# Softmax division placed before a point's chunk work, and key norms taken from sums of products, in an eight-core token-mixing kernel

### What is the reference?

```python
# token part: one attention over the batch for each of the 64 patches
q, k, v = [einsum('bnf,nfd->bnd', flat, W) + b for W, b in ...]
scores = einsum('bnd,cnd->nbc', q, k) / sqrt(192)
attn = einsum('nbc,cnd->bnd', softmax(scores), v)
att = _ln(attn, ln_g, ln_b) + flat @ p1_w + p1_b
h = softmax(chain(att) + att @ p2_w + p2_b, axis=2)
# recurrent part: 12 heads of 64, the 64 patches are the time steps
xn = _ln(layernorm(h), ln_in_g, ln_in_b)
k, v, q = [xn @ W.T + 0.1 * _modifier(xn, ...) for W in (Wk, Wv, Wq)]
k, v, q = [_ln(each head of 64, g, b) for each of the three]
def step(M, kvq):
    out_t = M @ q_t
    kn = k_t / (norm(k_t) + 1e-06)
    pred = M @ kn
    M_new = M - outer(pred + lr * (pred - v_t), kn)
# then a gate, a residual, a small feed-forward net with a LayerNorm, a residual
```

### What does the change do?

Five things change. In each step VectorE divides the probabilities of the pair before the rounds of point 1, not after them. The squared norm of a key is no longer formed by squaring the finished, transposed key on ScalarE and summing on TensorE; it is put together as rs² Σ g² k² + 2 rs Σ g b k + Σ b² from the squares that exist already, from 12 more columns of the key projection, and from a constant. The factor of the norm is multiplied into the 16-wide matrix at its end, on VectorE, and not into a 64-wide mask on GpSimd. For the last chunk the norm, the grams of the keys and the matrix are placed at rounds 15 to 17, before the query's rounds. The two LayerNorms ahead of the projection and the softmax maximum take fewer operations.

```diff
-ALL = 3 * KD
+ALL = 3 * KD + HEADS
+COL = (0, KD + HEADS, 2 * KD + HEADS)
...
-                self.k_scale, self.kT, self.norm = (15, 16, 18) if last else (16, 17, 19)
+                self.k_scale, self.kT, self.k_sum, self.norm, self.rates = (15, 16, 15, 15, 17) if last else (16, 17, 18, 19, 22)
...
-                at, width = ((0, 512), (512, KD - 512))[n]
-                col = m * KD + at
+                at, width = ((0, 512), (512, KD - 512 + (HEADS if m == 0 else 0)))[n]
+                col = COL[m] + at
...
+            def last_grams(m, half, signal):
+
+                settled(pe)
+                for i in range(HH // 2 * half, HH // 2 * (half + 1)):
+                    for odd in range(2):
+                        for g in range(NG):
+                            rows, tokens = slice(64 * odd, 64 * odd + 64), slice(G * g, G * g + G)
+                            last = mm(PS[tokens, (4, 0)[m] + odd, i * G:(i + 1) * G], kT[rows, i, odd, 0, tokens], kT[rows, i, odd, m, tokens])
+                last.then_inc(S[signal], 1)
...
-                    project(rows_at(j, 0), 0, 0, "k_mm")
+                    pe.wait_ge(S["fold_b"], 2)
+                    project(rows_at(j, 0, KD + HEADS), 0, 0, "k_mm")
...
-                if r == rounds[j].norm:
-                    pe.wait_ge(S["ksq_ready"], j + 1)
-                    settled(pe)
-                    for i in range(HH):
-                        last = mm(PS[:, 5, NORM_AT + 2 * i:NORM_AT + 2 * i + 2], ksq[:, i * P:(i + 1) * P], head_ones)
-                    last.then_inc(S["norm_mm"], 1)
...
-                    pe.wait_ge(S["norm_copied"], j + 1)
...
+                if j == CHUNKS - 1 and r == 17:
+
+                    pe.wait_ge(S["kqT_ready"], 4 * j + 2)
+                    pe.wait_ge(S["kb_ready"], j + 1)
+                    for half in range(2):
+                        last_grams(0, half, "last_n_mm")
...
-                    if r > rounds[j].grams and j < CHUNKS - 1:
+                    for half in range(2):
+                        last_grams(1, half, "last_a_mm")
...
+                if m == 1:
+                    act.wait_ge(S["ksum_ready"], j + 1)
...
-                    if j < CHUNKS - 1:
-                        act.wait_ge(S["norm_copied"], j + 1)
...
-                    act.wait_ge(S["kqT_ready"], 4 * j + 2)
-                    for o in range(2):
-                        rows = slice(o * HD, o * HD + HD)
-                        last = act.activation(ksq[rows, :].rearrange("p (i t) -> p i t", i=HH), kT[rows, :, o, 0, :], ACT.Square)
-                    last.then_inc(S["ksq_ready"], 1)
...
-                    rp = rstd_parts
-                    pool.wait_ge(S["cvar_ready"], j + 1)
-                    add(rp[:, 0:1], cvar[:, 1:2], eps[:, 0:1], "c1")
                     pool.wait_ge(S["c1"], j + 1)
-                    power(rp[:, 1:2], rp[:, 0:1], root[:, 0:1], "c2")
-                    pool.wait_ge(S["c2"], j + 1)
-                    pool.tensor_tensor(rp[:, 2:3], rp[:, 1:2], rp[:, 1:2], ALU.mult).then_inc(S["c3"], 1)
-                    pool.wait_ge(S["c3"], j + 1)
-                    pool.tensor_tensor(rp[:, 3:4], rp[:, 2:3], cvar[:, 1:2], ALU.mult).then_inc(S["c4"], 1)
-                    pool.wait_ge(S["c4"], j + 1)
-                    add(rp[:, 4:5], rp[:, 3:4], eps[:, 0:1], "c5")
-                    pool.wait_ge(S["c5"], j + 1)
-                    power(rp[:, 5:6], rp[:, 4:5], root[:, 0:1], "crstd_ready")
+                    power(rstd_parts[:, 2:4], rstd_parts[:, 0:2], root[:, 0:2], "crstd_ready")
...
+                if r == rounds[j].norm:
+                    pool.wait_ge(S["knorm_ready"], j + 1)
+                    power(norm[:, 1, :], norm[:, 0, :], square_root, "n1")
...
-                if r == rounds[j].q_scale:
-                    pool.wait_ge(S["norm_copied"], j + 1)
-                    power(norm[:, 1, :], norm[:, 0, :], square_root, "n1")
-                    pool.wait_ge(S["rn_ready"], j + 1)
-                    pool.tensor_tensor(nmat, mask_n.unsqueeze(1).to_broadcast([P, HEADS, G]),
-                                       norm[:, 5, :].unsqueeze(2).to_broadcast([P, HEADS, G]), ALU.mult).then_inc(S["ns_ready"], 1)
...
+            def fold_norm(k):
+
+                rows = (P, AUG)[k]
+                if k == 0:
+                    dve.wait_ge(S["fold_ready"], 6)
+                    dve.wait_ge(S["cw_ready"], 6)
+                    dve.scalar_tensor_tensor(out=kn_fold[:, :], in0=kn_g, scalar=2.0, in1=kn_b, op0=ALU.mult, op1=ALU.mult)\
+                       .then_inc(S["kn_products"], 1)
+                    dve.wait_ge(S["kn_products"], 1)
+                need(dve, "fold_b", k)
+                dve.tensor_tensor(heads(sq[0:rows, :]), heads(cw[0:rows, k, 0:KD]),
+                                  kn_fold[0:rows, :].unsqueeze(1).to_broadcast([rows, HEADS, HD]), ALU.mult).then_inc(S["fold_a"], 1)
+                dve.wait_ge(S["fold_a"], k + 1)
+                dve.tensor_reduce(cw[0:rows, k, KD:KD + HEADS], heads(sq[0:rows, :]), AX, ALU.add).then_inc(S["fold_b"], 1)
+
+            def fold_gains():
+
+                dve.wait_ge(S["fold_b"], 2)
+                dve.tensor_tensor(kn_fold[:, :], kn_b, kn_b, ALU.mult).then_inc(S["kn_products"], 1)
+                dve.wait_ge(S["kn_products"], 2)
+                dve.tensor_reduce(kn_b_sum, kn_fold[:, :], AX, ALU.add).then_inc(S["kn_products"], 1)
+                dve.wait_ge(S["kn_products"], 3)
+                dve.scalar_tensor_tensor(out=kn_fold[:, :], in0=kn_g, scalar=float(HD), in1=kn_g, op0=ALU.mult, op1=ALU.mult)\
+                   .then_inc(S["kn_products"], 1)
...
+                if t == 8 and 1 <= point <= 2:
+                    fold_norm(point - 1)
+                if (t, point) == (8, 3):
+                    fold_gains()
...
+                    dve.wait_ge(S["bvar_ready"], j + 1)
+                    dve.scalar_tensor_tensor(out=bhat, in0=attn, scalar=bvar[:, 0:1], in1=tok_g[:, :], op0=ALU.subtract, op1=ALU.mult)\
+                       .then_inc(S["bhat_ready"], 1)
+                    dve.wait_ge(S["bhat_ready"], j + 1)
                     dve.wait_ge(S["brstd_ready"], j + 1)
-                    dve.wait_ge(S["bvar_ready"], j + 1)
-                    dve.tensor_scalar(bhat, attn, bvar[:, 0:1], brstd[:, 1:2], ALU.subtract, ALU.mult).then_inc(S["bhat_ready"], 1)
-                    dve.wait_ge(S["bhat_ready"], 2 * j + 1)
-                    dve.tensor_tensor(bhat, bhat, tok_g[:, :], ALU.mult).then_inc(S["bhat_ready"], 1)
-                    dve.wait_ge(S["bhat_ready"], 2 * j + 2)
                     dve.wait_ge(S["p1_mm"], j + 1)
-                    dve.tensor_tensor(att, PS[:, 4, ATT:2 * ATT], bhat, ALU.add).then_inc(S["att_ready"], 1)
+                    dve.scalar_tensor_tensor(out=att, in0=bhat, scalar=brstd[:, 1:2], in1=PS[:, 4, ATT:2 * ATT], op0=ALU.mult, op1=ALU.add)\
+                       .then_inc(S["att_ready"], 1)
...
-                    dve.tensor_reduce(zmax, PS[:, 5, 2 * P:2 * P + ATT], AX, ALU.max).then_inc(S["zmax_ready"], 1)
-                    dve.wait_ge(S["zmax_ready"], j + 1)
-                    dve.tensor_scalar(zneg, zmax, -1.0, None, ALU.mult).then_inc(S["zneg_ready"], 1)
+                    dve.tensor_reduce(zneg, PS[:, 5, 2 * P:2 * P + ATT], AX, ALU.max, negate=True).then_inc(S["zneg_ready"], 1)
...
+                    dve.wait_ge(S["cvar_ready"], j + 1)
+                    dve.tensor_scalar(rstd_parts[:, 0:1], cvar[:, 1:2], EPS, None, ALU.add)
+                    dve.tensor_scalar(rstd_parts[:, 1:2], cvar[:, 1:2], 1.0 + EPS, EPS * EPS, ALU.mult, ALU.add).then_inc(S["c1"], 1)
...
-                    dve.wait_ge(S["c2"], j + 1)
+                    dve.wait_ge(S["crstd_ready"], j + 1)
                     dve.wait_ge(S["cvar_ready"], j + 1)
-                    dve.tensor_scalar(xn, h[j % 2], cvar[:, 0:1], rstd_parts[:, 1:2], ALU.subtract, ALU.mult).then_inc(S["x_ready"], 1)
-                    dve.wait_ge(S["x_ready"], j + 1)
-                    dve.wait_ge(S["crstd_ready"], j + 1)
-                    dve.tensor_scalar(xh, xn, rstd_parts[:, 5:6], None, ALU.mult).then_inc(S["xh_ready"], 1)
+                    dve.tensor_scalar(xh, h[j % 2], cvar[:, 0:1], rstd_parts[:, 3:4], ALU.subtract, ALU.mult)
+                    dve.tensor_scalar(xn, h[j % 2], cvar[:, 0:1], rstd_parts[:, 2:3], ALU.subtract, ALU.mult).then_inc(S["xh_ready"], 1)
...
+                    dve.tensor_copy(norm[:, 1, :], rows_at(j, 0, KD + HEADS)[:, KD:]).then_inc(S["kb_ready"], 1)
+                if r == rounds[j].k_sum:
+
+                    dve.wait_ge(S["kn_products"], 4)
+                    dve.wait_ge(S["ssq_ready"], 3 * j + 1)
+                    dve.tensor_tensor(heads(sq), heads(sq), kn_fold[:, :].unsqueeze(1).to_broadcast([P, HEADS, HD]), ALU.mult)\
+                       .then_inc(S["kg_ready"], 1)
+                    dve.wait_ge(S["kg_ready"], j + 1)
```

(102 more changed lines are left out.)

2 lines of the change are left out of this document (removed).

### Where does the old version spend its time?

The page is one execution under the profiler, slowest core; times in us unless marked ns, Lnnn a source line. Parts: engine busy times, 40 slices in busy tenths (PEclk is TensorE's granted clock), DMA queues, the critical chain, the costliest instruction groups (busy, mean ns, idle before and its releaser), DMA issues.

```text
span 572.0 us, 9862 instructions; the slowest of 8 cores (550.5 to 572.0 us)
## 1 busy us (share of the span) xinstructions
PE 443.6 (78%) x3986; PEld 275.2 (48%) x3986; DVE 206.4 (36%) x504; ACT 132.4 (23%) x361; POOL 91.5 (16%) x169
## 2 busy tenths in 40 slices
PE   0462999949779699798749988896499989787674
PEld 0130777816435255344326444463264545665563
DVE  0010021014772123446222455542224556535672
ACT  0010110001122333121107422221074221254010
POOL 0000000002101112331101240401012414015301
PEclk9865999969879899798869998989599999999898
DMA  8999999999989999979986896988658960000010
GB/s 232 323 339 335 328 338 304 294 322 318 328 271 303 321 311 327 334 234 321 314 315 259 259 340 270 292 316 284 233 180 291 390 266 9 15 3 0 15 22 8
DMA packets 30131, 142.47 MB, mean 249 GB/s; under 512 B 14420, under 2 KB 16405, under 8 KB 21141
## 3 DMA queue, kind: packets, MB, share of 16 engines
q1 hardware_dynamic: 30086, 141.84, 75.4%
HBM read 140.65 MB, written 1.18 MB: 248 GB/s over the span
## 4 chain that ended last, share of the span: by engine, by line
PE 42%; DMA 23%; DVE 16%; SPq 7%; POOL 6%; issue 3%; ACT 2%; POOLq 0%; DVEq 0%; ACTq 0%
PE PS L387 37%; DMA xt<-in_x 20%; SPq L346 5%; POOL region L897 5%; PE PS L390 4%; DMA i_scratch<-region 2%; SPq L312 2%; DVE probs L1360 2%; DVE region L1147 1%; ACT region L767 1%; DVE region L1153 1%; DVE region L1244 1%; DVE region L1256 1%; DVE region L1133 1%; PE PS L612 1%
## 5 line engine op out<-in xcount | busy, mean ns | idle before, releaser
L387 PE MATMUL PS<-w_kv,xt 128*64 128x384 f32 x768 | 162.1, 549 | 74.7 <-DMA xt<-in_x 74.7
L387 PEld LDWEIGHTS PS<-w_kv,xt 128*64 128x64 f32 x768 | 51.2, 149 | 132.6 <-DMA xt<-in_x 76.6
L387 PE MATMUL PS<-region 64*64 64x64 f32 (+6 forms) x1256 | 84.1, 279 | 5.6 <-DVE region L1280 2.3
L387 PEld LDWEIGHTS PS<-region 64*64 64x64 f32 (+4 forms) x1256 | 74.5, 154 | 11.6 <-issue 9.2
L867 ACT ACTIVATE probs<-PS,nmax 32x64 f32<-32x64 f32 x64 | 19.5, 305 | 200.9 <-DVE nmax L1354 200.1
L1344 DVE TENSOR_TENSOR pair_kT<-PS,params 96x256 f32<-96x256 f32 x32 | 13.4, 420 | 129.8 <-PE PS L387 129.4
L894 POOL TENSOR_TENSOR region<-region,powers 128x1 f32<-128x1 f32 (+1 forms) x32 | 6.3, 196 | 263.7 <-DVE region L1147 111.5
L897 POOL TENSOR_TENSOR region<-region,powers 128x1 f32<-128x1 f32 (+1 forms) x36 | 47.8, 1327 | 2.9 <-DVE region L1216 0.4
L387 PE MATMUL PS<-w_q,xt 128*32 128x192 f32 x768 | 45.7, 342 | 0.0
L982 POOL COPY x_own<-xt 128x48 f32<-128x48 f32 x64 | 13.5, 264 | 197.3 <-DMA xt<-in_x 137.9
L387 PE MATMUL PS<-cw,region 128*128 128x512 f32 (+3 forms) x96 | 36.1, 505 | 0.0
(11 more groups left out here) (156 smaller groups left out, 526.8 us busy)
## 6 DMA issues: line engine op xcount, KB each, us to landing
w_kv<-in_Wkv SPq DMA_DIRECT2D x32, 2304.0 KB, 12.3
w_q<-in_Wq SPq DMA_DIRECT2D x32, 1152.0 KB, 14.8
xt<-in_x SPq DMA_DIRECT2D x32, 384.0 KB, 12.0
region<-in_w SPq DMA_DIRECT2D x3, 2304.0 KB, 40.1
params<-in_params SPq DMA_DIRECT2D x1, 1217.0 KB, 19.7
cw<-in_kqvT SPq DMA_DIRECT2D x1, 1152.0 KB
region<-in_folds SPq DMA_DIRECT2D x1, 608.0 KB, 21.0
region<-in_w0T SPq DMA_DIRECT2D x1, 579.0 KB, 32.0
```

The costliest lines, as they stand in the source:

```text
L387: return nc.tensor.matmul(dst, lhsT, rhs, start=first, stop=last)
```

### What were the times without the change?

| | before |
|---|---|
| median of 3 runs | 570.62 us (569.82 to 571.24) |
| the profiled execution, its own time | 573.8 us |
| its span, slowest core (core 6) | 572.0 us |
| spans of the eight cores | 550.5 to 572.0 us |
| TensorE busy | 443.6 us (78%) |
| VectorE busy | 206.4 us (36%) |
| ScalarE busy | 132.4 us (23%) |
| GpSimd busy | 91.5 us (16%) |
| DMA | 142.47 MB |
| chain that ended last | TensorE 42%, DMA 23%, VectorE 16%, SyncE queue 7%, GpSimd 6% |

### Did it help?

The kernel now needs 2.5% less time.

The changed kernel takes 553.92 us (median; 550.18 to 557.0), the kernel before 570.22 us (564.76 to 571.24). The ratio is 0.9747, with an interval of 0.9695 to 0.980: 16 us faster, where 10 were forecast. Some executions of these programs have a lower clock on one die and are longer; the ratios here leave them out, which is why a ratio can differ from that of two medians.

A forecast was written before the change was run, and what follows sets the result against it. Two stages were taken to bound the slowest core: weight streaming up to about 470 us, then the last chunk's dependent chain. 570.6 less 8 (tail) less 1.5 (stream) gave about 561 us, 8 times in 10 between 553 and 567.

The forecast's parts named there:

- Most returns as waits for the stream: In the weight stream: of TensorE's 25.6 us idle for divided probabilities perhaps 12 goes, mostly returning as stream waits; 1 to 2 stay.
- the transfers were called the floor: In the weight stream: its own transfers were claimed as the floor, so only 1 to 2 us of gain would stay.
- a round that waited for a power: In the stream: TensorE's 25.6 us idle came mostly where VectorE first did a chunk's round that waited for a power.
- The tail gains about 8 us: Behind the stream, last chunk: 6 to 7 us kept from the earlier matrix store plus some 1.5 us from shorter LayerNorms and softmax maximum.
- the matrix is stored 10 to 12 us earlier: Last chunk: norm beside the transposes, product dropped, matrix built before the query's rounds; its store comes 10 to 12 us earlier.
- some of it is given back: Last chunk: VectorE's query work and third chunk's feed-forward rounds now stand ahead of the inversion; 4 us given back, 6 to 7 kept.
- The shorter LayerNorms and softmax maximum, 1.5 us: Ahead of the projection, counted in the tail: dropped GpSimd steps save some 1.5 us, an estimate.
- The rival, matrix trips through DRAM that queue behind the weight loads once more: Slowest core: shifted matrix trips queue behind weight loads, one more stall of about 12 us, ending at 574 us; slower 0.06.
- More work on VectorE, in idle time: VectorE: the added products, about 3 us a chunk, were claimed to lie in idle time.

### Why was the prediction right in its range and wrong in its reasons?

The forecast was 561 us between 553 and 567; 553.9 us came, within the range at its lower end. It was 9.5 us of gain, 8 of them behind the stream of weights and 1.5 in it. Measured, it is none behind the stream and 17 in it (means of the eight cores, each cut at its last weight matmul). That the time lies in the range is in part luck: the one term was 8 us too large and the other 15 us too small.

**The main cause.** Once in each of the first three chunks VectorE had four operations on 12 columns ahead of the division that TensorE waits for. They put it off by 0.8 us, and by 2.7 us in the first chunk, where they waited for a power on GpSimd. The last of them released a 1.48 us product on GpSimd, beside which the division took 1.53 us instead of 0.28. TensorE stood still for 3.9, 2.4 and 2.4 us, and the steps with these waits (each from one pair's key and value copy to the next one's) took 15.9, 14.3 and 14.2 us at a granted clock of 0.80, 0.91 and 0.92 of full speed. With only those four operations put one round later in the kernel before, behind the division, these steps take 10.9, 11.0 and 11.0 us at 0.97, 1.00 and 1.00, the last weight matmul starts 15.0 us earlier (17.2 in the changed kernel) and the kernel takes 556.5 us, 0.984 of before (0.969 to 0.999). The change removes this wait twice over: with the division put ahead alone it took 555.3 us, with everything but that 554.4 us, and with both 553.9 us.

**"Most returns as waits for the stream": the step that failed.** The prediction took TensorE's 25.6 us of waiting for the division, let 12 go and kept 1 to 2, because the transfers were called the floor. But the DMA engines had been idle for 35.7 us of the stream (mean of the cores), and were busy for only 0.68 of one stretch of 40 us, so the stream was not at its floor; they now are idle for 22.1 us. Of the 18.9 us of waiting that went, 7.6 did come back as waits for weights and 5.1 as other waits. The two kinds can be told apart: in the changed kernel with the division put back, TensorE waits 11.2 us longer for it, 9.2 us less for weights and 5.1 us less for others, and the last weight matmul starts at the same time (448.1 and 448.4 us). So those 11.2 us do return, as was said, and the 8 us of the three places do not. The prediction gave as their reason a round that waited for a power; that holds for one of these three places, and the slow division beside GpSimd's product stands nowhere in it. It also left out that TensorE's busy time up to the last weight matmul fell, by 10.9 us (367.1 to 356.3): its granted clock rose from 0.90 to 0.92 of full speed, and the products for the key norm, 1.40 us for each of the first three chunks on core 0 before, are gone.

**"The tail gains about 8 us": wrong.** From the last weight matmul to the end it is 94.3 us before and 94.4 after. That the matrix is stored 10 to 12 us earlier was right (10.0 us). That some of it is given back was right too, but all is, not 4 us. Two paths run side by side there: the inversion, and the third chunk's feed-forward with the reading of the state, the transposes and TensorE's fillers (products whose results nobody reads). The first stood on VectorE behind the second's sum; moved ahead of it, the inverse left 5.4 us earlier and the end did not move, since the solve waited on TensorE until the fillers were done. With 8 instead of 28 fillers besides, that stretch was 92.7 us against 94.8, one execution each. In the changed kernel TensorE ended its fillers 1.5 us before the solve on seven cores, and on the slowest one, where they took 7.30 us instead of 6.42, the solve followed them at once: a path as long, or nearly, stood beside the one that the prediction followed.

**The shorter LayerNorms and softmax maximum, 1.5 us: smaller.** From the last weight matmul to the squares of the last keys core 0 takes 34.9 us instead of 35.8, 0.9 us less. From the last weight matmul to the end nothing of it is left.

**The rival, matrix trips through DRAM that queue behind the weight loads once more:** the trips did get longer, but there was no added stall of 12 us. The first chunk's matrix takes 5.7 us from its store to its way back instead of 3.0, and its inverse 11.0 instead of 10.0 (means of the cores). The longest wait for weights on the slowest core is 13.6 us after 12.0, and the two longest late steps of the stream, 18 and 26, take 41.1 us together after 41.8 (means).

**More work on VectorE, in idle time:** right. It is busy for 214.9 us after 206.4, and the kernel is faster.

### What carries over to other kernels?

Look at what stands ahead of the operation that feeds the bottleneck, and at what those operations set off on a neighbouring engine. Here four tiny operations delayed a division and released a product that slowed it fivefold; one round's delay of the four was worth 15 us of the stream. Two fixes of one wait do not add up, so each should be run alone before either is credited. Not every wait is worth the same: 8 us in three places gave nearly all of the gain, and 11 us elsewhere came back as other waits. And before a gain is called lost to the stream, take the DMA share of the stretch: in this kernel idle DMA time of the stream was time that could be won.

Behind the stream, follow every path to the join and not just the one that the chain of waits names; if two are of the same length, a shorter one moves nothing.

### What did the runs show of the hardware that was not expected?

A division of 64x128 elements on VectorE took 1.53 us beside a GpSimd product of 1.48 us and 0.28 us without it, and so more than five times as long. It goes the other way too: a GpSimd power on 128x12 elements took 2.27 us in the kernel before and 2.87 us once in the changed one, in the last chunk, where VectorE's new product of the squares and gains (1.00 us) ran beside it. The Trainium skill, "SBUF — State Buffer", section "SBUF: two separate sides", says that a VectorE operation with two inputs in SBUF takes the shared pair against a GpSimd operation that reads there; the product of squares and gains has two such inputs, and the 2.87 us agree.

A power on GpSimd took longer with more elements: 0.56 us for 128x1, 0.72 for 128x2, 2.27 for 128x12.
